# Small graph layer with swapped 16-column products in four output groups, merged VectorE operations, and a new order of GpSimd's splits

### What does this kernel compute?

```python
# small layer; A is the normalised adjacency, self-loops included
deg  = segment_sum(ones, dst)                 # src, dst: edges and loops
dinv = where(deg > 0, rsqrt(deg), 0)
def conv(x, W, b):
    h   = x @ W                               # 512x512 @ 512x16, then 512x16 @ 16x512
    msg = h[src] * (dinv[src] * dinv[dst])[:, None]
    return segment_sum(msg, dst) + b
h = relu(layernorm(x))
x = x + conv(relu(conv(h, W1, b1)), W2, b2)

# edge network ahead of it
e   = mish(mish(concat(h[src], h[dst], edge_attr) @ W1 + b1) @ W2 + b2)
u   = mish(concat(h, segment_sum(e, dst)) @ W3 + b3)
x   = x + layernorm(h + u @ W4 + b4)
```

### What does the change do?

In the small layer the columns of `W1` become the stationary operand, padded with zeros from 16 to 32; each of the four 128-row chunks of the contraction writes 32 partitions of its own of the bank. VectorE copies these partial products to SBUF, and a second product with `fold` (a 0/1 matrix) adds the four groups and turns the result back. The products of `t2` with `CT` and the identity also write four groups of 32 partitions, and the product with `W2` sums them over 128 partitions, with `W2` repeated four times. Twelve VectorE operations on 16 columns become four on all four tiles. GpSimd's splits of the L3 weights go layer by layer, partly behind `t2` and behind the first splits of `h`; L3 waits for them layer by layer. In the last rounds of the block before, ScalarE normalises the last tile ahead of an eviction. Besides, the edge network's first two tiles go through ScalarE and VectorE side by side, a wait of TensorE there goes from step 3 to step 4, and VectorE's statistics, shifts and splits in the counting loop go between its rounds instead of in lumps.

```diff
 # GpSimd
-            eng.dma_start(l2w1[:, :, :], rows(ins["L2_gnn_W1"])).then_inc(s["l2_in"], 16)
-            eng.dma_start(l2w2[:, :], ins["L2_gnn_W2"]).then_inc(s["l2_in"], 16)
+            eng.memset(l2w1[:, :, :], 0.0).then_inc(s["consts"], 1)
+            eng.memset(l2w2[:, :], 0.0).then_inc(s["consts"], 1)
+            eng.memset(t2[:, :, :], 0.0).then_inc(s["consts"], 1)
+            eng.wait_ge(s["consts"], 10)
+            eng.dma_start(l2w1[:, :, 0:DH], rows(ins["L2_gnn_W1"])).then_inc(s["l2_in"], 16)
+            for c in range(NT):
+                eng.dma_start(l2w2[c * PAD:c * PAD + DH, :], ins["L2_gnn_W2"]).then_inc(s["l2_in"], 16)
...
-            for c in range(LAYERS * NT):
-                at = slice(c * D, (c + 1) * D)
-                eng.wait_ge(s["hi_done"], 3 * NT + FT + c + 1)
-                eng.tensor_tensor(wx_lo[:, at], wx_raw[:, at], wx_hi[:, at].bitcast(f32), ALU.subtract
-                                  ).then_inc(s["lo_done"], 1)
+            def low_weights(l):
...
+            low_weights(0)
             eng.wait_ge(s["w4_ready"], NT)
             for c in range(NT):
...
+            eng.wait_ge(s["t2_done"], 1)
+            low_weights(1)
...
             for t in range(NT):
                 low_h(t)
+            low_weights(2)
 # ScalarE, end of the block before
-                    if d and t > 2 * d:
+                    if d and 2 * d < t < NT + 2 * d - 1:
                         take_hT(NT * (before + 1), t - 2 * d - 1, bank[0:2])
...
-                    if not d and t > 2 * d:
+                    if t > 2 * d and (not d or t >= NT + 2 * d - 1):
                         take_hT(NT * (before + 1), t - 2 * d - 1, bank[0:2])
 # ScalarE, first edge tiles (VectorE likewise)
-            for n in range(8):
-                step(n, n % 4, split=n >= 1, second=n >= 3, finish=n >= 4)
+            for n in range(2):
+                eng.wait_ge(s["preA"], n + 1)
+                eng.activation(eA[:, n, :], bank[n][:, :], ACT.Exp).then_inc(s["expA"], 1)
+            for n in range(2):
+                eng.wait_ge(s["sqA"], n + 1)
+                eng.activation(uA[:, n, :], uA[:, n, :], ACT.Ln, bias=1.0, scale=0.5).then_inc(s["logA"], 1)
...
+            for n in range(2, 8):
+                step(n, n % 4, split=n >= 3, second=n >= 3, finish=n >= 4)
 # TensorE
-                if n == 3:
+                if n == 4:
                     eng.wait_ge(s["u_x"], NT - 1)
...
-                product(bank[4 + i][:, 0:DH], [hT[:, c, i * P:(i + 1) * P] for c in range(NT)],
-                        [l2w1[:, c, :] for c in range(NT)]).then_inc(s["t1_ready"], 1)
+                for c in range(NT):
+                    mm = eng.matmul(bank[4 + i][c * PAD:(c + 1) * PAD, 0:P], l2w1[:, c, :], hT[:, c, i * P:(i + 1) * P],
+                                    start=True, stop=True)
+                mm.then_inc(s["t1_parts"], 1)
+
+            def small_fold(i):
+                eng.wait_ge(s["t1_parted"], i + 1)
+                eng.matmul(bank[4 + i][:, 0:DH], parts[:, i, :], fold[:, :], start=True, stop=True
+                           ).then_inc(s["t1_ready"], 1)
...
             transpose_h(3 * NT, 0, bank[0:2])
+            small_weights(0)
             transpose_h(3 * NT, 1, bank[0:2])
-            small_weights(0)
+            small_weights(1)
+            small_fold(0)
             transpose_h(3 * NT, 2, bank[0:2])
-            small_weights(1)
+            small_fold(1)
+            small_weights(2)
             transpose_h(3 * NT, 3, bank[0:2])
-            small_weights(2)
+            small_fold(2)
             small_aggregate(0)
             small_weights(3)
             small_aggregate(1)
+            small_fold(3)
             small_aggregate(2)
             small_aggregate(3).then_inc(s["a1_ready"], 1)
-            eng.wait_ge(s["t2_done"], NT)
+            eng.wait_ge(s["t2_done"], 1)
             for c in range(NT):
-                eng.matmul(bank[3][0:DH, c * P:(c + 1) * P], t2[:, c, :], ident[:, :],
-                           start=(c == 0), stop=False, skip_group_check=True)
+                eng.matmul(bank[3][c * PAD:(c + 1) * PAD, :], t2[:, c, :], CT[:, c, :], start=True, stop=False,
+                           skip_group_check=True)
             for c in range(NT):
-                mm = eng.matmul(bank[3][0:DH, :], t2[:, c, :], CT[:, c, :], start=False, stop=(c == NT - 1),
-                                skip_group_check=True)
+                mm = eng.matmul(bank[3][c * PAD:(c + 1) * PAD, c * P:(c + 1) * P], t2[:, c, :], ident[:, :],
+                                start=False, stop=True, skip_group_check=True)
 # VectorE
-            for a, b in EA_PARTS[1:]:
-                with eng.Fori(a, b) as i:
-                    for q in range(4):
-                        count(4 * i + q, q)
-                for t in range(NT):
-                    if a == 1:
...
-                        statistics(LN_IN0, xres, t)
-                    if a == 5:
-                        shift(LN_IN0, t)
-                if a == 5:
-                    low_qkv(0)
+            for t in range(NT):
+                count_quad(1 + t)
+                eng.wait_ge(s["x_in"], 16)
+                statistics(LN_IN0, xres, t)
+            with eng.Fori(5, 11) as i:
+                count_quad(i)
+            for t in range(NT):
+                shift(LN_IN0, t)
+            for c in range(NT):
+                count_quad(11 + c)
+                low_qkv(0, [c])
...
+                eng.tensor_copy(parts[:, t, :], bank[4 + t][:, 0:P]).then_inc(s["t1_parted"], 1)
...
-            for t in range(NT):
-                eng.tensor_tensor(t2[:, t, :], bank[3][:, t * DH:(t + 1) * DH], t1[:, t, :], ALU.add).then_inc(s["a1_sum"], 1)
-            for t in range(NT):
-                eng.wait_ge(s["a1_sum"], t + 1)
-                eng.scalar_tensor_tensor(t2[:, t, :], t2[:, t, :], dinv[:, t:t + 1], l2b1[:, :], ALU.mult, ALU.add).then_inc(s["a1_bias"], 1)
-            for t in range(NT):
-                eng.wait_ge(s["a1_bias"], t + 1)
-                eng.tensor_scalar(t2[:, t, :], t2[:, t, :], 0.0, dinv[:, t:t + 1], ALU.max, ALU.mult).then_inc(s["t2_done"], 1)
+            eng.tensor_tensor(each, bank[3][:, 0:NT * DH].rearrange("p (t d) -> p t d", d=DH), t1[:, :, :], ALU.add
+                              ).then_inc(s["a1_sum"], 1)
+            eng.wait_ge(s["a1_sum"], 1)
+            eng.tensor_tensor(each, each, by_tile, ALU.mult).then_inc(s["a1_sum"], 1)
+            eng.wait_ge(s["a1_sum"], 2)
+            eng.tensor_tensor(each, each, l2b1[:, :].unsqueeze(1).to_broadcast([P, NT, DH]), ALU.add).then_inc(s["a1_sum"], 1)
+            eng.wait_ge(s["a1_sum"], 3)
+            eng.scalar_tensor_tensor(each, each, 0.0, by_tile, ALU.max, ALU.mult).then_inc(s["t2_done"], 1)
```

More of the change, by code:

```diff
@@ L39, in gnn_stack_kernel @@
     HALF = N // 2
+    PAD = P // NT
     BASE = 4096
@@ L102, in gnn_stack_kernel @@
         w2_lo = sb("w2_lo", [P, NT, D], f32r)
-        l2w1 = sb("l2w1", [P, NT, DH])
-        l2w2 = sb("l2w2", [DH, D])
+        l2w1 = sb("l2w1", [P, NT, PAD])
+        l2w2 = sb("l2w2", [P, D])
         l2b1 = sb("l2b1", [P, DH])
         t1 = sb("t1", [P, NT, DH])
-        t2 = sb("t2", [P, NT, DH])
-        a2 = sb("a2", [DH, N])
+        t2 = sb("t2", [P, NT, PAD])
+        a2 = sb("a2", [P, N])
+        fold = sb("fold", [P, DH])
         e_raw = WA[:, 5:8, :].rearrange("p l w -> p (l w)")[:, 0:T * DE].rearrange("p (t d) -> p t d", d=DE)
@@ L150, in gnn_stack_kernel @@
         ff_now = mask[:, 2:4, :]
+        parts = mask[:, 0, :].rearrange("p (t n) -> p t n", n=P)
         with ExitStack() as a:
@@ L180, in gnn_stack_kernel @@
         s = {name: ctx.enter_context(nc.semaphore(name)) for name in """
-            consts ident_done idx_in idx_float idx_T idx_taken win_range win_shift win_row
+            consts ident_done idx_in idx_float idx_T idx_taken win_range win_row
             x_in wq_in wk_in wv_in wo_in f1_in f2_in bcol_in
@@ L197, in gnn_stack_kernel @@
             w4_ready x2_ready
-            t1_ready t1_taken a1_ready a1_sum a1_bias t2_done a2_ready a2_taken xb_done
+            t1_parts t1_parted t1_ready t1_taken a1_ready a1_sum t2_done a2_ready a2_taken xb_done
             o2_ready x3_ready
@@ L252, in _ @@
                     eng.dma_start(xres[:, :, :], rows(ins["x"])).then_inc(s["x_in"], 16)
-            eng.wait_ge(s["win_shift"], 1)
+            eng.wait_ge(s["win_range"], 5)
             eng.dma_start(win[0:1, :], win_i[:, :]).then_inc(s["win_row"], 16)
@@ L430, in _ @@
             gather_dst((2 * QUADS - 1) % 4, (2 * QUADS - 1) // 4)
-            for c in range(LAYERS * NT):
-                at = slice(c * D, (c + 1) * D)
-                eng.wait_ge(s["hi_done"], 3 * NT + FT + c + 1)
-                eng.tensor_tensor(wx_lo[:, at], wx_raw[:, at], wx_hi[:, at].bitcast(f32), ALU.subtract
-                                  ).then_inc(s["lo_done"], 1)
+            def low_weights(l):
```

(105 more changed lines are left out.)

### What does the profiler show before the change?

The page is one execution under the profiler, slowest core; times in us unless marked ns, Lnnn a source line. Parts: engine busy times, 40 slices in busy tenths (PEclk is TensorE's granted clock), DMA queues, the critical chain, the costliest instruction groups (busy, mean ns, idle before and its releaser), DMA issues.

```text
span 812.9 us, 13240 instructions
## 1 busy us (share of the span) xinstructions
PE 756.1 (93%) x3669; PEld 567.1 (70%) x3670; DVE 613.2 (75%) x1120; ACT 425.5 (52%) x841; POOL 286.2 (35%) x290
## 2 busy tenths in 40 slices
PE   6889888899899997999999999999999997879996
PEld 5667776564357446888888888888888643837774
DVE  7898778997646417999999999999999437435567
ACT  3444112341533117888888888878888335332340
POOL 2311101001320167766666566666540005520120
PEclk9899999999999999999999999999999989569999
DMA  9521304004000368866656555565541100000001
GB/s 242 196 102 73 125 1 180 28 2 143 27 0 2 140 163 213 195 173 174 175 110 129 114 124 117 122 122 122 117 90 27 53 1 20 1 0 1 0 0 52
DMA packets 41674, 74.73 MB, mean 92 GB/s; under 512 B 12723, under 2 KB 17227, under 8 KB 41262
## 3 DMA queue, kind: packets, MB, share of 16 engines
q0 software_dynamic: 18352, 46.24, 24.8%
q1 hardware_dynamic: 23294, 28.13, 11.0%
HBM read 66.75 MB, written 7.60 MB: 91 GB/s over the span
## 4 chain that ended last, share of the span: by engine, by line
PE 76%; DVE 14%; ACT 4%; issue 3%; DMA 1%; POOL 0%; DVEq 0%; ACTq 0%; SPq 0%; POOLq 0%
PE banks L709 9%; PE banks L985 7%; PE banks L972 7%; PE banks L974 7%; PE banks L973 7%; PE banks L738 4%; PE banks L715 4%; PE banks L717 4%; PE banks L716 4%; PE banks L950 3%; PE banks L991 2%; PE banks L967 2%; PE banks L955 2%; PE banks L956 2%; DVE smx L1284 2%
## 5 line engine op out<-in xcount | busy, mean ns | idle before, releaser
L406 POOL DMA_INDIRECT WA<-dst_table,idx_now x68 | 113.7, 1671 | 20.7 <-issue 20.7
L972 PE MATMUL banks<-w_hi,h_hi 128*128 128x512 f32 x272 | 107.7, 396 | 0.0
L973 PE MATMUL banks<-w_lo,h_hi 128*128 128x512 f32 x272 | 107.6, 396 | 0.0
L974 PE MATMUL banks<-w_hi,h_lo 128*128 128x512 f32 x272 | 107.6, 395 | 0.0
L397 POOL DMA_INDIRECT WA<-src_table,idx_now x68 | 75.7, 1113 | 36.9 <-POOL idx_now L393 26.4
L985 PEld LDWEIGHTS banks<-oh,mB 128*128 128x128 f32 x600 | 77.5, 192 | 7.3 <-issue 1.5
L985 PE MATMUL banks<-oh,mB 128*128 x600 | 74.5, 269 | 0.9 <-issue 0.9
L1421 DVE SCALAR_TENSOR_TENSOR mB<-uB,banks 128x512 f32<-128x512 f32 x68 | 46.8, 688 | 22.7 <-ACT uB L622 21.5
L617 ACT ACTIVATE eA<-banks 128x512 f32<-128x512 f32 x68 | 40.6, 597 | 39.8 <-PE banks L956 39.2
L973 PEld LDWEIGHTS banks<-w_lo,h_hi 128*128 128x128 f32 x272 | 51.3, 189 | 12.5
L974 PEld LDWEIGHTS banks<-w_hi,h_lo 128*128 128x128 f32 x272 | 51.2, 188 | 12.3
(11 more groups left out here) (258 smaller groups left out, 1835.4 us busy)
## 6 DMA issues: line engine op xcount, KB each, us to landing
WA<-in_L_gnn_W SPq DMA_DIRECT2D x6, 1024.0 KB, 6.8
eaT<-eaT_dram SPq DMA_DIRECT2D x34, 128.0 KB, 2.4
WA<-in_L_gnn_W POOLq DMA_DIRECT2D x4, 1024.0 KB, 10.1
eaT_dram<-eaT_out SPq DMA_DIRECT2D x3, 1280.0 KB, 4.5
WA<-in_L_gnn_Ws SPq DMA_DIRECT2D x3, 1024.0 KB, 5.4
WA<-in_edge_attr SPq DMA_DIRECT2D x2, 768.0 KB, 10.3
WA<-src_table,idx_now POOLq DMA_INDIRECT x68, 3.5
WA<-dst_table,idx_now POOLq DMA_INDIRECT x68, 4.8
```

Of the source, the lines that this page charges most:

```text
L406: eng.indirect_dma_start(out=G[:, 2 * k + j, :], out_offset=None, in_=dst_table, in_offset=bass.IndirectOffsetOnAxis(ap=idx_now[:, k, 2 + ...
L972: eng.matmul(to, hi, w2_hi[:, c, :], start=False, stop=False)
L973: eng.matmul(to, hi, w2_lo[:, c, :], start=False, stop=False)
L974: mm = eng.matmul(to, lo, w2_hi[:, c, :], start=False, stop=(c == NT - 1))
```

### How fast was the old version?

| | before |
|---|---|
| median of 3 runs | 816.11 us (815.06 to 817.02) |
| profiled execution, its own time | 814.43 us |
| its span in the trace | 812.9 us |
| mean granted TensorE clock over the span | 0.962 |
| TensorE matmul (PE) busy | 756.1 us (93%) |
| VectorE (DVE) busy | 613.2 us (75%) |
| ScalarE (ACT) busy | 425.5 us (52%) |
| GpSimd (POOL) busy | 286.2 us (35%) |
| chain that ended last: PE, DVE, ACT, issue | 76%, 14%, 4%, 3% |

### What was expected?

The prediction saw the change act at three places on the path that sets the end: counting stage, edge network's start, small layer. Gains of 2, 1.5, 1.5, 1.4 and 2 us sum to 8.4, perhaps 1 more: 807 us, range 801.5 to 812.

### Faster or slower?

Faster: a run takes 1.3% less time than it did.

| | before | after |
|---|---|---|
| median, same chip | 815.59 us (814.95 to 817.02) | 805.04 us (802.70 to 808.34) |
| ratio, 95% interval | | 0.9868 (0.9846 to 0.9891) |
| profiled execution, its own time | 814.43 us | 808.34 us |
| its span | 812.9 us | 806.6 us |
| mean granted TensorE clock | 0.962 | 0.966 |

The change saves 10.6 us, 1.3%.

The account below looks back on a forecast made before the run.

Parts of the forecast that it names:

- output groups that overlap on TensorE: Small layer: overlap shrinks the swapped product from 1.73 us to near 1.1; partial overlap saves about 2 us into a2.
- the early parts: Counting stage and edge network's start: statistics between rounds give back 2 us, a dropped eviction wait 1.5 us.
- GpSimd's splits: Splits on GpSimd: they end well before they are needed, so nothing was counted.
- the products into a2: Small layer, two products taking 5.9 us together: with partial overlap of the groups about 2 us go.
- the edge network's start: TensorE idles 2.76 us for an eviction no longer waited for; ScalarE's chain then limits, so 1.5 us gain.
- VectorE's operations: Small layer, between aggregation and next product: 2.86 us become about 1.4 with four longer operations, a gain of 1.4.
- The stage up to the end of the aggregation: Small layer: swapped product and earlier last tile, less about two fold loads of 0.23 us, gain 1.5 us; aggregation unchanged.
- the earlier last tile on ScalarE: Before the small layer's aggregation: counted with the swapped product in one gain of 1.5 us, no size of its own.
- an earlier rise from the swapped products: Small layer: swapped products raise TensorE's clock earlier, perhaps 1 us more on top of the 8.4 us sum.
- the counting stage: VectorE's lump of statistics starves TensorE and halves its clock; statistics between the rounds give back 2 us.
- the rival's own condition: Part of the slower case at 819.5 us: counting stays bound by VectorE; slower had chance 0.05.
- The rival side: Groups do not overlap, folds wait for copies, about 1.2 us for each of four tiles: 819.5 us; slower 0.05.

### Why was the prediction right, and which terms were off?

The prediction, 807 us with a range of 801.5 to 812, holds the 805.04 us. Its direction and its main mechanism, output groups that overlap on TensorE, were right. But its sum of 8.4 us, and perhaps 1 more, comes near the measured 10.6 partly by luck: it counted 3.5 us for the early parts, which gave about 1, and nothing for GpSimd's splits, which gave about 1.9, and it had the products into a2 too small.

**The main cause is the small layer.** With the counting loop and the edge network's start as before, and only the small layer and the splits changed, the kernel took 805.12 us against 815.25, ratio 0.9872 (0.9855 to 0.9889): the whole gain within its interval (0.9868 for the full change). In every profile with all of the small layer changed the stretch from the end of the W4 product to L3's first product is 33.6 us; before it is 40.2. By cause these 6.7 us are 3.5 for the grouped products into a2, 1.6 for the swapped W1 product, about 1.9 for GpSimd's splits out of VectorE's way, about 0.6 for the merged VectorE operations and 0.1 not assigned, less 1.0 that the clock takes back. The rest of the 10 us by which the median fell lies outside this stretch.

**The two products into a2: 2 us were forecast, 3.5 came.** The forecast took the groups to overlap in part. They overlap fully: eight records of 1.06 us at half clock start within 0.85 us, and the stage took 2.37 us instead of 5.86. At that clock eight 512-column passes one after another, at the 0.85 us between passes of the W2 product that follows, would take 6.8 us, an estimate; the next products started after 1.71, a quarter. The Trainium skill ("TensorEngine Tiling (Array Packing)", Theoretical Speedup) gives up to 4x for a dimension of at most 32; this trace agrees, with 6.8 against 1.71 us.

**GpSimd's splits: nothing was forecast, about 1.9 us came.** The prediction counted nothing because the splits end well before they are needed. That holds: the old order ended at 709.7 us and the new one at 711.6, both before the first split of `h` for L3 (717.3 us after). What it left out is what a split does to VectorE beside it. In the two profiles with the old order (the kernel before, and the early parts alone), VectorE's operation ahead of the first transposition took 1.54 us beside a split; in the six with the new order no split ran there and it took 0.75. TensorE's first transposition started 2.90 us behind the W4 product with the old order and 2.10 with the new, also where the W1 product was put back. In the chain between the aggregation and the products into a2, one operation took 1.30 us (1.29 in the other profile) beside a split with the old order, where others of the same line took 0.22; the new order holds that split back until the chain is done. That is 0.8 and about 1.1 us. No run changed the order of the splits alone, so this is read from the rows of eight profiles and not from a time.

**VectorE's operations: 1.4 us were forecast, 1.7 came, but only about 0.6 by merging.** Four operations on 128x64 take 0.22 to 0.23 us each and follow each other every 0.26; the gap on TensorE fell from 2.86 to 1.16 us. The 2.86 us held the one operation of 1.30 us; without its excess of 1.1 us the gap would have been about 1.8, an estimate from these durations. So the term came out near its size for another reason than the one given.

**The stage up to the end of the aggregation: 1.5 us were forecast, 2.5 came.** The swapped product takes 0.65 us for eight records where the old one took 1.73, both at half clock; the forecast had it at near 1.1. With the W1 product put back alone the stage was 22.0 us instead of 20.4 (22.9 before): 1.6 us of the 2.5 are the swap, after copy and fold are paid. Of the rest, 0.8 are GpSimd's splits; the earlier last tile on ScalarE, which the forecast counted in, has at most 0.1.

**A cost that was not forecast: 1.0 us.** Before, the clock rose between 713 and 714 us, ahead of the expansion by W2 at 717.2. With the products into a2 shortened, the expansion now starts at half clock, with 0.85 us per pass instead of 0.43, and the stretch from its first product to L3 grew from 7.94 to 8.93 us. The forecast hoped for an earlier rise from the swapped products (1 us); the granted clock stayed at 0.50 from 690 to 710 us. So the stretch gained 2.50 + 1.70 + 3.49 - 0.03 - 0.99 = 6.67 us.

**A gain that was not forecast: up to 2.7 us in L3.** From its first product to the end L3 takes 87.8 us in the profile before and 85.1 us in three profiles of kernels with all of the small layer changed, where its first products run at a granted clock of 1.00; in two others the clock fell to half there and L3 took 87.9. One execution of the changed kernel thus accounts for itself: span 801.8 us against 812.9, of which 6.7 are the small layer, 2.7 L3's clock and 1.8 lie ahead of the W4 product (11.1 in all, to rounding). What decides the clock at L3's start was not settled: it fell after 2.83 us of idle TensorE in one execution and stayed up after 3.07 us in another. Three extra products that fill this gap gave 85.1 us and a median of 803.42 us, not clearly below the change. The changed kernel's two executions above 807 us had a mean granted clock of 0.966, its six others (802.1 to 805.5 us) 0.971 to 0.978. So the clock goes with the time, but how often unprofiled executions start L3 at full clock stays open, and so does the part of the median that it explains.

**The early parts: 3.5 us were forecast, about 1 came.** This step failed. Alone they gave 814.22 us against 815.25, ratio 0.9981 (0.9969 to 0.9994), 0.5 to 2.5 us. In the counting stage (2 us forecast) the hole at 25 us and its half clock did vanish, but VectorE's work is the same, and a wait of 2.2 us on ScalarE came at 52 us (VectorE's waits for ScalarE over the stage are 3.6 us, 3.7 before): the stage ends 0.1 to 0.2 us earlier. This was the rival's own condition, "counting stays bound by VectorE". At the edge network's start (1.5 us forecast) the wait of 2.76 us went and the second layer started 3.2 us earlier in the changed kernel's first profile, but the pipeline paid it back: there with 3.35 us for the gather of step 4, in its second profile with 2.2 us for VectorE's split of the first layer, in the kernel with the early parts alone with 0.82 us for the gather and 1.83 for that split. The last scatter of that kernel came 0.5 us earlier than before. A gap at the start of a pipeline is worth only what the slowest supplier behind it leaves.

**A collision that was suspected does not explain the time.** In the first profile of the changed kernel the gather of step 4 took 7.9 us from issue to landing, and a 1 MB weight load had moved ahead into it. With that load put later the time was 805.61 us, no better, and in a second profile of the unaltered change the load was early and step 4 waited for no gather.

**The rival side did not come true.** It had copies and folds lengthen the chain by 4.8 us. A copy takes 0.28 us, the folds stand behind other work in TensorE's order, and only the first waited for its copy (0.37 us).

### What carries over to other kernels?

When a product has few output columns, make them the stationary operand and give each chunk of the contraction its own group of output partitions: the streamed passes overlap, here fully, and one later product over 128 partitions can do the sum. Read what each part of a dependent chain is worth from interval ends in the trace, and look for what it does to TensorE's clock in the next stage, both ways. A gap closed at the start of a pipeline, or a lump moved inside a stage bound by the same engine, comes back as another wait unless the engine that limits gets less to do. And when a step takes several times as long as its like (1.30 us against 0.22 here), see what ran on the other engines beside it before it is priced: work that is itself off the path can lengthen work that is on it.

### What was not expected of the hardware?

TensorE was shown busy without a break while 16-column products streamed under 128x128 loads (5.00 of 5 us from 700 to 705, before and after), and its granted clock stayed at 0.50 all through; it rose only within the 512-column passes that follow (between 713 and 714 us before, between 714 and 715 after), with TensorE idle 2.86 us before and 1.16 us after in between. What raised it there is not shown. Four float32 products (eight records) in four groups of 32 columns took 1.71 us, as long as one product alone would by the 0.85 us of a record. And VectorE's operation on 128x512 ahead of the first transposition took 1.54 us in both profiles in which a split of GpSimd ran beside it, and 0.75 in the six in which none did.
